# The row of group means added by a TensorE matmul instead of by GpSimd

## The edit

GpSimd no longer adds `mrow` to `m1`. Instead a last matmul is appended to the first product: weights `hl_rows` (64 x 128, float32r, with ones in rows 0 and 32 and zeros elsewhere) and, as moving data, `mean_hl` (64 x 64, float32r, read eight times over to 512 columns). Row 0 of `mean_hl` is the mean times the scale f, rounded to float32r, and row 32 holds the remainder of that rounding. The bank thus holds f times the mean beside the product, and ScalarE's copy with scale 1/f gives the same `m1`. VectorE makes `mean_hl` in three small operations per image in `centre`, and `hl_rows` once; it waits for ScalarE's copy in place of GpSimd's addition. `mrow` is a single buffer.

```diff
-        mrow = [sb(f"b_mrow{i}", [P, C]) for i in range(2)]
+        mrow = sb("b_mrow", [P, C])
+        mean_hl = [sb(f"b_mean_hl{i}", [C, C], F32R) for i in range(2)]
+        hl_rows = sb("b_hl_rows", [C, P], F32R)
+        hl_fill = sb("b_hl_fill", [C, P])
...
-                n, total = 0, 3 * len(pairs)
+                n, total = 0, 3 * len(pairs) + (i == 0)
...
+                if i == 0:
+                    last = nc.tensor.matmul(ps[:, CV, :], hl_rows[:, :],
+                                            mean_hl[b % 2][:, :].unsqueeze(1).broadcast_to([C, RB, C]),
+                                            start=False, stop=True, skip_group_check=True)
                 last.then_inc(conv_done, 1)
...
+                hl = mean_hl[bn % 2]
+                v.tensor_scalar(hl[0:32, :], mrow[0:32, :], col["f"][0:32], None, ALU.mult)
+                step(v.tensor_scalar(hl[32:C, :], mrow[32:C, :], col["f"][32:C], None, ALU.mult))
+                step(v.scalar_tensor_tensor(hl[32:C, :], mrow[32:C, :], col["f"][32:C], hl[32:C, :].bitcast(F32),
+                                            ALU.mult, ALU.subtract))
...
-                    dve.wait_ge(m1_ready, k + 1)
+                    dve.wait_ge(m1_evac, k + 1 + GIVEN)
...
+            v.memset(hl_fill[:, :], 0.0).then_inc(hl_made, 1)
+            dve.wait_ge(hl_made, 1)
+            for row in (0, 32):
+                last = v.memset(hl_fill[row:row + 1, :], 1.0)
+            last.then_inc(hl_made, 1)
+            dve.wait_ge(hl_made, 2)
+            v.tensor_copy(hl_rows[:, :], hl_fill[:, :])
...
-            def add_mean(k):
-                pool.wait_ge(m1_evac, k + 1 + GIVEN)
-                if k % NB == 0:
-                    pool.wait_ge(next_ready, k // NB + 1)
-                rows = m1[:, :].rearrange("p (r o) -> p r o", o=C)
-                nc.gpsimd.tensor_tensor(rows, rows, mrow[k // NB % 2][:, :].unsqueeze(1).broadcast_to([P, RB, C]), ALU.add)\
-                    .then_inc(m1_ready, 1)
...
-                add_mean(k)
```

More of the change, by code:

```diff
@@ L723, in phase_b @@
         y_done, y_evac, v_sum, v_diff = map(sem, ("y_done", "y_evac", "v_sum", "v_diff"))
-        m1_evac, m1_ready = sem("m1_evac"), sem("m1_ready")
+        m1_evac, hl_made = sem("m1_evac"), sem("hl_made")
         z_hi, z_lo, conv_done, out_evac = map(sem, ("z_hi", "z_lo", "conv_done", "out_evac"))
@@ L733, in phase_b @@
         CG = NP + 1
-        STEPS = 36
+        STEPS = 38
         banks_at = lambda k: [g for g in (2 * k + NF, 2 * k + NF + 1) if g < NG]
@@ L1059, in fix_modes @@
             def fix_modes(bn, step):
-                mean_row = mrow[bn % 2]
+                mean_row = mrow
                 dve.wait_ge(mrow_done, bn + 1)
```

## The computation

```python
def _gn(v, G=32, eps=1e-5):
    g = v.reshape(B_, H_, W_, G, C_ // G)
    m = jnp.mean(g, axis=(1, 2, 4), keepdims=True)
    s = jnp.var(g, axis=(1, 2, 4), keepdims=True)
    return ((g - m) / jnp.sqrt(s + eps)).reshape(v.shape)

x = x + _L0_conv_ref(_gn(x), w_pos_r, w_pos_i, w_neg_r, w_neg_i)
#   rfft2 -> top and bottom 32 x 32 modes times (i, o) weights -> irfft2
x = x + _L1_conv_ref(_gn(x), kernels, 0)
#   conv_general_dilated, 3x3, stride 1, padding 1, NHWC
```

## Where the time went without the edit

| what | value |
|---|---|
| time, median of 3 runs | 3026.22 us (3024.94 to 3027.34) |
| time of the profiled execution | 3025.31 us |
| its span in the trace | 3023.3 us |
| TensorE matmul, busy | 2606.1 us (86%) |
| VectorE, busy | 2518.9 us (83%) |
| ScalarE, busy | 1607.1 us (53%) |
| GpSimd, busy | 1074.7 us (36%) |
| line 1206, column differences on GpSimd | 545.8 us, 512 of 1087 ns |
| line 1214, row of means on GpSimd | 341.9 us, 256 of 1336 ns |

### One profiled run, no edit

How to read it: one execution, slowest core, us unless ns; L and a number is a source line. 1 busy time by engine, 2 the same in 40 slices (tenths; PEclk the granted TensorE clock), 3 DMA queues, 4 the chain that set the end, 5 groups by cost and what they waited for, 6 DMA issues and landing times.

```text
span 3023.3 us, 74919 instructions
## 1 busy us (share of the span) xinstructions
PE 2606.1 (86%) x30635; PEld 2233.5 (74%) x30635; DVE 2518.9 (83%) x3759; ACT 1607.1 (53%) x2075; POOL 1074.7 (36%) x821
## 2 busy tenths in 40 slices
PE   5999996433349999999999998999999899989999
PEld 2344433332348989989898998999899899989998
DVE  5777774532348999999999999999999999999998
ACT  4767673100125555556565555656556565655554
POOL 3344341000004434434343444434344434434343
PEclk9999998667769999999999999999999999999999
DMA  9999997999944645745565474546456554745563
GB/s 275 337 334 315 290 317 177 293 247 235 235 105 119 157 124 126 173 116 135 137 158 129 125 174 121 137 129 170 114 139 165 130 134 127 175 113 135 131 151 111
DMA packets 1223699, 530.02 MB, mean 175 GB/s; under 512 B 540248, under 2 KB 1211992, under 8 KB 1220312
## 3 DMA queue, kind: packets, MB, share of 16 engines
q1 hardware_dynamic: 1144628, 445.80, 57.2%
q10 hardware_dynamic: 77572, 71.31, 9.7%
q0 software_dynamic: 1184, 8.39, 0.7%
HBM read 370.25 MB, written 155.19 MB: 174 GB/s over the span
## 4 chain that ended last, share of the span: by engine, by line
issue 33%; POOL 21%; DVE 8%; PE 8%; ACT 0%; POOLq 0%; DVEq 0%; ACTq 0%
POOL b_vb L1206 13%; POOL b_m L1214 8%; PE ps L872 6%; DVE b_zl L1138 2%; PE ps L846 1%; PE ps L840 1%; DVE b_ob L1157 1%; DVE b_ob L1152 1%; DVE b_vb L1133 1%; DVE b_ob L1153 1%; DVE b_xm L1028 1%; DVE b_vb L1134 1%; ACT b_zh L973 0%; PE ps L820 0%; DVE b_xm L1038 0%
## 5 line engine op out<-in xcount | busy, mean ns | idle before, releaser
L1206 POOL TENSOR_TENSOR b_vb<-b_yb 128x512 f32<-128x512 f32 x512 | 545.8, 1087 | 1530.4 <-ACT b_yb L963 1406.7
L1138 DVE SCALAR_TENSOR_TENSOR b_zl<-b_vb,b_sc,b_zh 128x1024 f16<-128x1024 f32 x512 | 658.8, 1311 | 63.0 <-ACT b_zh L973 54.5
L872 PE MATMUL ps<-b_wh,b_zh 128*128 128x192 f16 (+2 forms) x6080 | 628.4, 240 | 63.3 <-DVE b_ob L1157 46.2
L973 ACT ACTIVATE b_zh<-b_vb,b_sc 128x1024 f16<-128x1024 f32 x512 | 576.3, 1145 | 190.0 <-DVE b_vb L1134 181.3
L872 PE MATMUL ps<-b_wl,b_zh 128*128 128x192 f16 (+2 forms) x6080 | 622.9, 239 | 0.0
L872 PE MATMUL ps<-b_wh,b_zl 128*128 128x192 f16 (+2 forms) x6080 | 622.8, 239 | 0.0
L872 PEld LDWEIGHTS ps<-b_wh,b_zh 128*128 128x128 f16 x6080 | 493.8, 98 | 120.1 <-DVE b_ob L1157 51.3
L963 ACT ACTIVATE b_yb<-ps 128x512 f32<-128x512 f32 x512 | 306.1, 599 | 492.1 <-PE ps L846 483.6
L872 PEld LDWEIGHTS ps<-b_wh,b_zl 128*128 128x128 f16 x6080 | 498.1, 98 | 24.5
L872 PEld LDWEIGHTS ps<-b_wl,b_zh 128*128 128x128 f16 x6080 | 498.1, 98 | 24.5
L1157 DVE SCALAR_TENSOR_TENSOR b_ob<-ps,b_sc,b_ob 128x512 f32<-128x512 f32 x512 | 382.7, 748 | 22.5 <-DVE b_ob L1153 0.9
(11 more groups left out here) (155 smaller groups left out, 2954.9 us busy)
## 6 DMA issues: line engine op xcount, KB each, us to landing
room<-x SPq DMA_DIRECT2D x256, 512.0 KB, 5.7
b_xt<-x SPq DMA_DIRECT2D x256, 512.0 KB, 6.6
out<-b_ob SPq DMA_DIRECT2D x256, 512.0 KB
b_om<-modes_o ACTq DMA_DIRECT2D x32, 512.0 KB, 6.6
modes_o<-m_o ACTq DMA_DIRECT2D x64, 192.0 KB
modes_x<-a_xc POOLq DMA_DIRECT2D x8, 1024.0 KB, 5.8
room<-L_conv_w_pos_r SPq DMA_DIRECT2D x4, 2048.0 KB, 24.2
room<-L_conv_w_pos_i ACTq DMA_DIRECT2D x4, 2048.0 KB, 22.6
```

What stands on the lines that cost most here:

```text
L872: last = nc.tensor.matmul(ps[:, CV + i, (row + q0) * C:(row + q1) * C], z[:, pair % RING, part, :], w[:, part, q0:q1, :].rearrange("p q o ...
L973: nc.scalar.activation(z_slot(zh, g), v_slot(g), ACT.Copy, scale=of("rstd", g // NY)).then_inc(z_hi, 1)
L1138: v.scalar_tensor_tensor(z_slot(zl, g), v_slot(g), of("rstd", g // NY), z_slot(zh, g), ALU.mult, ALU.subtract).then_inc(z_lo, 1)
L1206: nc.gpsimd.tensor_tensor(vb[:, g % 4, :, 0:2, :], cols[:, :, :, 0:PH], cols[:, :, :, 1:1 + PH], ALU.subtract)\
```

## Measured

The edit cost 2.3% of the run time.

| | before | after |
|---|---|---|
| median | 3025.58 us (4 runs, 3024.16 to 3027.34) | 3094.62 us (4 runs, 3091.76 to 3096.75) |
| ratio | | 1.0227, 95% interval 1.0210 to 1.0245 |
| span of the profiled execution | 3023.3 us | 3095.0 us |
| TensorE matmul, busy | 2606.1 us | 2727.9 us |
| VectorE, busy | 2518.9 us | 2478.3 us |

A forecast was written before the change was run, and what follows sets the result against it. The prediction took TensorE to set the pace in the image phase: 64 us for the matmul, less 9 and 6 absorbed, plus 1 for VectorE, gave +50 us, so 3076 us, range 3060 to 3094 us.

The forecast's parts named there:

- TensorE sets the pace where the change acts: Image phase: TensorE busy for all 21.51 us of three plain blocks, VectorE 19.84; removing GpSimd's addition buys nothing directly.
- the strongest way to the other side: Image phase: VectorE, over 92% busy, is the true pacemaker; less GpSimd work ends near 3005 us; chance of faster 0.05.
- 512 columns cost about 0.23 us: End of each block's first product: 256-column float32r matmuls follow every 0.11 to 0.12 us, so 512 columns cost about 0.23.
- The weight load, put at 0.02 us uncovered: New matmul's own weight load, behind two narrow matmuls of 64 columns: partly uncovered, 0.02 us on average per block.
- Nothing else was put down for the matmul: New matmul in each of 256 blocks: columns and weight load alone, 0.25 us a block, 64 us in all.
- 9 us in TensorE's waits: TensorE waited 36 times for VectorE's output additions; there the matmul only fills a wait, taking back 9 us.
- 6 us by less traffic of GpSimd: VectorE's pieces for the next image may be done a little earlier; 6 us allowed over the run.
- Three more VectorE operations an image, put at 1 or 2 us: Three more small VectorE operations per image cost 1 or 2 us; 1 entered the sum.

## Looking back

### Why the prediction was wrong in size and right in direction

**The main cause: the matmul costs TensorE 0.54 us, not 0.25, in each of the 207 blocks that TensorE paces.** These are 25 in each of the first seven images and all 32 of the last. In the other 49, which are blocks 16 to 21 and block 31 of the first seven images, VectorE also makes the statistics and weights of the next image, and it sets the pace. In 24 of the 25 blocks of an image the change added 0.52 to 0.55 us, and 0.43 in the one right behind blocks 16 to 21; 207 x 0.54 = 112 us. Taking the matmul out of the changed kernel, with everything else as it is, brought it from 3094.62 to 3003.67 us, 91 us: the 112 us less 21 us by which the blocks that VectorE paces were shorter with the matmul than without it.

The runs split the 0.54 us, by the time of a plain block (one without a t bank; 7.17 us before the change, 7.71 after):

| part of the 0.54 us | shown by |
|---|---|
| 0.22 us, 512 columns at about one a cycle | 128 rows in float16: the plain block takes 7.39 us against 7.17 without a matmul |
| 0.08 us, its float32r weight load in the open | at 128 rows in float32r, from behind a matmul of 256 columns to behind one of 64: 7.42 to 7.50 us |
| 0.03 us, float32r in place of float16, cause open | at 128 rows, from float16 behind a matmul of 64 columns to float32r behind one of 256: 7.39 to 7.42 us |
| 0.21 us, a 64-row shape among 128-row ones | from 128 rows to 64: 7.50 to 7.71 us |

- *TensorE sets the pace where the change acts.* Right for plain blocks and blocks with a t bank: with both the addition and the matmul gone, a plain block takes 7.17 us as before, and a TensorE cost that was added or taken away showed in each such block. For the same reason the strongest way to the other side, VectorE as the true pacemaker everywhere and a time near 3005 us, did not come. It missed 7 of the 32 blocks of an image: there VectorE paces, and they had been counted by TensorE's waits alone.
- *512 columns cost about 0.23 us, by the spacing of the 256-column float32r matmuls.* Right, 0.22 us.
- *The weight load, put at 0.02 us uncovered.* Mis-sized: float32r in place of float16 cost 0.11 us, and 0.08 of them went when the matmul was moved from behind one of 64 columns to behind one of 256, so that much is the load, which 64 columns take too little time to hide. The other 0.03 stayed, and their cause is open. The Trainium skill, "TensorE: Matmul & The Clock Gate", section "LDWEIGHTS (loading the stationary operand)", gives columns / 1.2 as the nanoseconds of a load. For 128 columns that makes an estimate of 107 ns, of which 0.08 us would stay open behind a matmul of 64 columns, as such a one takes 0.03 us (64 of the 1,024 columns that six matmuls pass in 0.44 us). The measured 0.08 us agrees. Its section "Weight-path perf modes" says that the fast load is not used for FP32. The traces agree: the load is recorded at 0.19 us in float32r and at 0.10 in float16, where it cost nothing that can be seen.
- *Nothing else was put down for the matmul.* This is the step that failed most, by 0.21 us a block. The prediction read the spacing from matmuls that use 128 rows of the array and gave it to one that uses 64. With 128 rows and weights of zero in the new ones, the plain block fell from 7.71 to 7.50 us: the matmul no longer started 0.10 us late, and the next product came 0.11 us sooner behind it. With 64 rows the 0.10 us ahead of it are there whether it passes 512 columns or 64. The Trainium skill, "TensorEngine Tiling (Array Packing)", section "Key Properties", says that changing the tiling mode drains the engine. A delay at each of the two changes of shape agrees with that, but the runs show only that the 64 rows cause it, not the drain itself.
- *What is absorbed: 9 us in TensorE's waits and 6 us by less traffic of GpSimd.* Mis-sized, and to the other side: 69 us. The 49 blocks that VectorE paces did not become longer by the matmul, as the forecast had counted (49 x 0.54 = 26 us at its true price), but 7 x 6.1 = 43 us shorter.
  - That the matmul is hidden is shown for blocks 16 to 21: with the matmul and also an addition on GpSimd as before (of zeros) they take 57.1 us an image against 57.4 before. It is not so for block 31 (the time up to ScalarE's copy of it), which took 13.3 us in that kernel against 11.4 before.
  - Of the 43 us, GpSimd's addition is 22: with addition and matmul both out the kernel took 3003.67 us against 3025.84. This price depends on the rest. With the matmul in place, taking the addition out brought the kernel from 3147.25 to 3094.62 us, 53 us.
  - The other 21 us came along with the matmul. About 15 of them lie in blocks 16 to 21, 54.9 us an image without the matmul and 52.8 with it. Two VectorE passes of 1984 elements an image take 2.2 us each if they start ahead of one of GpSimd's column differences, and about 3.0 if behind it; the longer blocks of the changed kernel happened to put both ahead, by 0.02 to 0.05 us, which gave 1.55 us. The first pass also had 0.54 us more time in the longer block in which it begins. The last 6 us are in block 31, 10.85 us without the matmul and 9.98 with it.
  - In block 31 the clock plays the larger part. It stayed at 2.4 GHz in five of images 1 to 6 after the change, in four without addition and matmul, and in one before. Where it stayed there, block 31 took 10.25 us before and 9.7 after; the mean went from 11.43 to 9.98.
- *Three more VectorE operations an image, put at 1 or 2 us.* Small, 6.1 us of VectorE's time in all eight images; what they cost the kernel was not measured by itself.

Two errors of opposite sign thus partly cancelled, which is luck. The matmul was short by 0.29 us a block, 74 us over 256 blocks; the relief was short by 54 us. With their balance the forecast of +50 us would have been about +70, and +69 was measured. Even the cheapest form tried, 128 rows in float16, left the kernel 0.74% slower than before (3050.83 against 3028.58 us): its 0.22 us in 207 blocks, 46 us, outweighs the 22 us that GpSimd's addition costs without the matmul.

### What to carry to other kernels

Work taken from an idle engine and given to the pacing one costs its full price in every block that this one paces; the price of a matmul is its columns plus what its shape, its weight type and its neighbours add, so take it from a matmul of the same rows, type and place, or fill it up with zero weights to the shape of its neighbours (3094.62 to 3074.15 us here). Look for the blocks in which another engine paces, and count them by block times rather than by the first engine's waits: added work can vanish there (blocks 16 to 21, 57.1 us with the matmul and 57.4 before), and here relief showed only there. Where two engines meet over a shared access, a shift of 0.1 us decides whether a pass is held up (2.2 or 3.0 us), and such gains should not be credited to the change that happened to bring them.

### What the runs showed of the hardware

- A single float32r matmul of 64 rows among matmuls of 128 rows cost 0.21 us over the same matmul with 128 rows, by the recorded starts 0.10 ahead of it and 0.11 behind it, at a granted clock of 1.00.
- A float32r weight load of 128 columns cost 0.08 us behind a matmul of 64 columns (block of 7.50 us) and nothing of this behind one of 256 (7.42); a float16 load in the first place could not be seen.
- VectorE operations with two inputs in SBUF were held up until the end of a GpSimd operation that had started first. In the kernel before, two of them are seen beside the addition of line 1214 (VectorE first, GpSimd second):

```profile
1592.15 1.16 DVE L1038 SCALAR_TENSOR_TENSOR b_xm<-b_oc 128x31 f32<-128x31 f32 x1
...
1602.17 1.14 DVE L1054 SCALAR_TENSOR_TENSOR b_sc<-b_sc 128x1 f32<-128x1 f32 x1
```
```profile
1591.93 1.30 POOL L1214 TENSOR_TENSOR b_m<-b_m,b_mrow 128x512 f32<-128x512 f32 x1 [0.29 <-ACT b_m L978]
...
1602.04 1.26 POOL L1214 TENSOR_TENSOR b_m<-b_m,b_mrow 128x512 f32<-128x512 f32 x1 [0.30 <-ACT b_m L978]
```

  The second is an operation on one element a partition, which takes 0.16 us where GpSimd is idle. Both end within 0.1 us of GpSimd's addition (1593.31 and 1593.23; 1603.31 and 1603.30). The Trainium skill, "SBUF — State Buffer", section "SBUF: two separate sides", calls the port pair that the two engines share an exclusive lock, held for the whole of an instruction by whichever starts first; among the VectorE operations that take part it counts those with two inputs in SBUF. Both pairs of rows agree. It also went the other way: behind a VectorE pass that had started 0.05 us ahead, GpSimd's difference took 3.08 us, and its mean is 1.11 us.
- In the stretch up to block 31, with TensorE partly idle, the granted clock stayed at 2.4 GHz in some images and fell to 1.2 GHz for a part in others of the same run, 9.70 us at a mean of 1.00 against 11.35 us at 0.85 after the change.
